# The LoRA branch of a fused pre-LN attention and dense layer: products of 128 rows in place of 64, and A times x in two column halves

## The chip, the cores and the metric

The kernel runs on all 8 cores of one Trainium2 chip, without any exchange between them. Each core has half of the tokens of one of four sequences (1024 rows of x) and computes its output rows alone; for the keys and values it also normalises and projects the 1024 rows of the other half. The metric is the device time in microseconds (us) of the slowest core, from one launch.

## The reference

Activations x are (4, 2048, 4096) in float32. Cut to what matters:

```python
x = x + attn(layernorm(x), wq, wk, wv, wo)      # 32 heads in 4 groups over 8 kv heads of 128, groups summed
xn = layernorm(x)
base  = xn @ kernel + bias                      # 4096 x 4096
A_eff = einsum('bn,nri->bri', gate, lora_A)     # 16 LoRAs of rank 32, gate is one-hot
B_eff = einsum('bn,nor->bor', gate, lora_B)
delta = (xn @ A_eff.T) @ B_eff.T + (xn @ lora_A_shared.T) @ lora_B_shared.T
out = x + base + delta
```

The gated LoRA and the shared one have rank 32 each. The kernel puts them together to rank 64: A_cat holds both A, B_cat both B.

## The kernel before

Each engine has a program of its own, written out by hand (sync_prog, scalar_prog, vector_prog, tensor_prog, gpsimd_prog), and they are tied by counting semaphores: `t_` is raised by TensorE, `a_` by ScalarE, `v_` by VectorE, `d_` by a DMA. Each engine works its list in order, and a wait holds all that stands behind it.

The stages on TensorE: first the normalised x is transposed (L683) and projected to K, V and Q (L689), interleaved with the attention of the heads before (scores L752, transposes L765, P times V L777). Then come 64 groups of 8 matmuls of the output projection (wo_mm, L824), whose results VectorE adds to xr, and the transposes of the second layernorm. These give xn2, in two halves of 512 tokens (`xn2[0]`, `xn2[1]`), with the 4096 features as 32 chunks (kc) of 128 partitions.

The last stage is the dense layer. Its output is cut into 8 column blocks (nb) of 512 and 8 token tiles (t) of 128, and each of these 64 output blocks has its PSUM bank (`cbank[t]`: psP0, psP1, psT, psO and the four banks of psS). `ker_quarter(nb, t, q)` multiplies 8 of the 32 chunks: xn2 is the stationary operand (128 by 128), the slice `kerb[j % 9]` of the kernel, j = 4 nb + q, streams (128 by 512), L851. `lora_mm(nb, t)` adds the LoRA part with one matmul into the same bank (L857): stationary Ax_bf, 64 rows by 128 tokens, streaming B_cat, 64 rows by 512 columns. VectorE adds bias and x to the result (L658, L666), and SyncE's queue writes it out.

The first column block is in another order. Its tiles 0 to 3 come first, quarter by quarter, with the last transposes `ln_t(23)` behind the second quarter. Then Ax is computed: for each half c of the tokens, 32 matmuls of A_cat (stationary, 128 rows by 64 columns) with xn2[c] into psS[0:64], L873. ScalarE copies each half to Ax_bf in bfloat16 (L490). When the first copy is there, TensorE adds the LoRA part of tiles 0 to 3. When the second is there, it goes on with tiles 4 to 7, whose banks are those of psS.

Where B_cat comes from: the gated half (s_tmpb, 32 rows of 4096) is loaded by SyncE's queue between the stores of x, after `store_xnew(6)`. The shared half (lbst, float32, turned into bfloat16 on the way) is loaded by GpSimd's queue behind slice 3 of the kernel. GpSimd's queue loads all the slices of the kernel (L962): slice 0 when the last P times V is done (`t_o` at 32), slices 1 to 8 while the last groups of the output projection end, all others when TensorE has used the buffer. The memory of Ax_bf is that of the two buffers vf0 and vf1 of the attention stage, and B_cat lies over buffers of P, PT and xr.

Of the kernel before, what the change touches and what calls it, by code (L numbers as in the profile page):

```python
# [8 lines left out]
BF16 = mybir.dt.bfloat16  # L9
AF = mybir.ActivationFunctionType  # L10
# [3 lines left out]
D = 4096  # L14
NH = 8
NKC = 32
TOWN = 1024
CH = 512
# [19 lines left out]
def own_group(h, what, c):  # L38

    return 32 + 6 * h + head_groups(h).index((what, c))  # L40
# [46 lines left out]
def build_nc():  # L87
# [14 lines left out]
    lbst = nc.dram_tensor("lbst", [32, D], F32, kind="ExternalInput").ap()  # L102
    out = nc.dram_tensor("out", [TOWN, D], F32, kind="ExternalOutput").ap()

    s_xnew = nc.dram_tensor("s_xnew", [TOWN, D], F32, kind="Internal").ap()
    s_tmpb = nc.dram_tensor("s_tmpb", [32, D], BF16, kind="Internal").ap()
    ident = nc.inline_tensor(np.eye(128, dtype=ml_dtypes.bfloat16), name="ident").ap()

    def sb(name, shape, dt, off_kib):
        return nc.alloc_sbuf_tensor_at(name, shape, dt, offset=SBUF_BASE + int(off_kib * KiB)).ap()  # L110
# [26 lines left out]
    stats = sb("stats", [128, 128], F32, 200.5)  # L137
    asm = sb("asm", [128, 8], F32, 201.25)
    vf = [sb("vf0", [128, CH], BF16, 201.5), sb("vf1", [128, CH], BF16, 202.5)]
    Ax_bf = sb("Ax_bf", [64, TOWN], BF16, 201.5)  # L140

    wos = [sb(f"wos{i}", [128, D], BF16, off) for i, off in enumerate((168, 176, 184, 50, 136, 128, 144, 160))]
    xr = [sb(f"xr{i}", [128, D], F32, off) for i, off in enumerate((64, 80, 64, 80, 96, 32, 96, 32))]
    x2tm = sb("x2tm", [128, D], BF16, 152)
    kerb = [sb(f"kerb{i}", [128, D], BF16, off) for i, off in enumerate((192, 168, 176, 184, 50, 136, 128, 144, 160))]
    B_cat = sb("B_cat", [64, D], BF16, 100)
    bias_sb = sb("bias_sb", [128, D], F32, 32)
    res = [sb(f"res{i}", [128, 512], F32, 112 + 2 * i) for i in range(8)]

# [1 line left out]
    psS = nc.alloc_psum_tensor("psS", [128, 2048], F32).ap()  # L151
# [5 lines left out]
    cbank = [psP[0], psP[1], psT, psO] + [psS[:, i * 512:(i + 1) * 512] for i in range(4)]  # L157
# [3 lines left out]
    A3 = A_cat.rearrange("p (kc r) -> p kc r", r=64)  # L161

    def x_buf(t):
        return t % 4 if t < 8 else t % 2
# [29 lines left out]
    with contextlib.ExitStack() as stx:  # L194
        sem = lambda nm: stx.enter_context(nc.semaphore(nm))
# [9 lines left out]
        d_xr = [sem(f"d_xr{i}") for i in range(8)]  # L205
        d_xnew = [sem(f"d_xnew{i}") for i in range(8)]
        d_ker = [sem(f"d_ker{i}") for i in range(9)]
        d_bcat = [sem("d_bcat0"), sem("d_bcat1")]
        d_bias = sem("d_bias")
        d_res = [sem(f"d_res{i}") for i in range(8)]  # L210
        d_out = [sem(f"d_out{i}") for i in range(8)]
# [3 lines left out]
        t_vt = sem("t_vt")  # L215
# [4 lines left out]
        t_ax = sem("t_ax")  # L220
# [10 lines left out]
        a_ax = sem("a_ax")  # L231
# [13 lines left out]
        def sync_prog(e):  # L245
            e.dma_start(out=idn[:, :], in_=ident).then_inc(d_idn, 16)
            e.dma_start(out=gate_b[:, :], in_=gate_bi).then_inc(d_gate, 16)

            for t in range(16):
                src = x_oth if t < 8 else x_own  # L250
                if t >= 4:
                    e.wait_ge(a_norm, t - 3 if t < 10 else t - 1)
                if t in (4, 5):
                    e.wait_ge(d_ring[t - 4], 16)
                if t == 6:
                    e.wait_ge(d_x[1], 32)
                if t == 8:
                    e.wait_ge(d_x[3], 32)
                e.dma_start(out=xb[x_buf(t)][:, :], in_=src[(t % 8) * 128:(t % 8 + 1) * 128, :]).then_inc(d_x[x_buf(t)], 16)

            e.wait_ge(t_grp, 32)
            for k in range(33):
                if k >= 2:
                    e.wait_ge(v_lora, k - 1)
                src = lat[k] if k < 16 else lbt[k - 16] if k < 32 else last
                e.dma_start(out=lraw[k % 2][:, :], in_=src).then_inc(d_lraw[k % 2], 16)
            e.wait_ge(v_lout, 2)
            e.dma_start(out=s_tmpb.rearrange("r (a c) -> (r a) c", a=4), in_=lout[:, :]).then_inc(d_tmp, 16)

            def load_xr(qt):  # L270
                e.dma_start(out=xr[qt][:, :], in_=x_own[qt * 128:(qt + 1) * 128, :]).then_inc(d_xr[qt], 16)

            def store_xnew(qt):
                e.wait_ge(v_wo, 8 * qt + 8)
                e.dma_start(out=s_xnew[qt * 128:(qt + 1) * 128, :], in_=xr[qt][:, :]).then_inc(d_xnew[qt], 16)

            e.wait_ge(t_grp, own_group(7, "V", 0) + 1)
            load_xr(0)
            load_xr(1)
            for qt in (0, 1):  # L280
                store_xnew(qt)
                e.wait_ge(a_norm, 17 + qt)
                e.wait_ge(d_xnew[qt], 16)
                load_xr(qt + 2)
            e.wait_ge(t_pt, 128)
            e.wait_ge(t_o, 32)
            load_xr(4)
            load_xr(5)
            store_xnew(2)
            store_xnew(3)  # L290
            for qt in (4, 5):
                store_xnew(qt)
                e.wait_ge(a_norm, 17 + qt)
                e.wait_ge(d_xnew[qt], 16)
                load_xr(qt + 2)
            store_xnew(6)
            e.wait_ge(a_norm, 23)
            e.wait_ge(d_xnew[6], 16)
            e.wait_ge(d_tmp, 16)
            e.dma_start(out=B_cat[0:32, :], in_=s_tmpb).then_inc(d_bcat[0], 16)  # L300
            store_xnew(7)
            e.wait_ge(a_norm, 24)
            e.wait_ge(d_xnew[7], 16)
            e.dma_start(out=bias_sb[:, :], in_=bias_b).then_inc(d_bias, 16)

            for idx in range(64):
                nb, t = divmod(idx, 8)
                e.wait_ge(v_out, idx + 1)
                e.dma_start(out=out[t * 128:(t + 1) * 128, nb * 512:(nb + 1) * 512],
                            in_=res[idx % 8][:, :]).then_inc(d_out[idx % 8], 16)  # L310
            for i in range(8):
                e.wait_ge(d_out[i], 128)

        def scalar_prog(e):
# [172 lines left out]
                load_res(idx)  # L487
            for c in range(2):
                e.wait_ge(t_ax, c + 1)
                e.activation(Ax_bf[:, c * CH:(c + 1) * CH], psS[0:64, c * 512:(c + 1) * 512], AF.Copy).then_inc(a_ax, 1)  # L490
            for idx in range(8, 64):
                load_res(idx)

# [174 lines left out]
        def tensor_prog(e):  # L668
# [185 lines left out]
                    op.then_inc(t_kq, 1)  # L854

            def lora_mm(nb, t):
                e.matmul(cbank[t], Ax_bf[:, t * 128:(t + 1) * 128], B_cat[:, nb * 512:(nb + 1) * 512],  # L857
                         start=False, stop=True).then_inc(t_c, 1)

            e.wait_ge(a_lt, 48)  # L860
# [7 lines left out]
                    ln_t(23, x2tm)  # L868
            e.wait_ge(v_lout, 3)
            e.wait_ge(a_lt, 64)  # L870
            for c in range(2):
                for kc in range(NKC):
                    op = e.matmul(psS[0:64, c * 512:(c + 1) * 512], A3[:, kc, :],  # L873
                                  xn2[c][:, kc * CH:(kc + 1) * CH], start=(kc == 0), stop=(kc == NKC - 1))
                op.then_inc(t_ax, 1)
            e.wait_ge(a_ax, 1)
            e.wait_ge(d_bcat[0], 16)
            e.wait_ge(d_bcat[1], 16)
            for t in range(4):
                lora_mm(0, t)  # L880
            e.wait_ge(a_ax, 2)
            for t in range(4, 8):
                for q in range(4):
                    ker_quarter(0, t, q)
                lora_mm(0, t)
            for idx in range(8, 64):
                nb, t = divmod(idx, 8)
                e.wait_ge(v_out, idx - 7)
                for q in range(4):
                    ker_quarter(nb, t, q)  # L890
                lora_mm(nb, t)

        def gpsimd_prog(e):
# [61 lines left out]
            for j in range(32):  # L955
                if j == 0:
                    e.wait_ge(t_o, 32)
                elif j < 9:
                    e.wait_ge(t_wo, 56 + j)
                else:  # L960
                    e.wait_ge(t_kq, j - 8)
                e.dma_start(out=kerb[j % 9][:, :], in_=ker[j // 4, j % 4]).then_inc(d_ker[j % 9], 16)  # L962
                if j == 3:
                    e.wait_ge(a_norm, 23)
                    e.wait_ge(d_xnew[6], 16)
                    e.dma_start(out=B_cat[32:64, :], in_=lbst).then_inc(d_bcat[1], 16)

        with nc.Block() as block:
            @block.sync
            def _(e):  # L970
                sync_prog(e)

            @block.scalar
            def _(e):
                scalar_prog(e)

            @block.vector
            def _(e):
                vector_prog(e)

            @block.tensor
            def _(e):
                tensor_prog(e)

            @block.gpsimd
            def _(e):
                gpsimd_prog(e)
# [57 lines left out]
```

## Time and profile before

| | |
|---|---|
| median of 3 runs | 1447.13 us (1447.06 to 1519.32) |
| profiled execution, its own time | 1448.93 us |
| its span, slowest core (core 0) | 1447.4 us |
| spans of all cores | 1439.5 to 1447.4 us |
| mean granted TensorE clock by core | 0.987 to 0.994 |
| busy: TensorE, its weight loads, VectorE, ScalarE, GpSimd | 95%, 48%, 42%, 26%, 6% |

The span runs from the first to the last instruction of a core in the profiled execution, and its own time also has what lies around that. All times in the rows below count from the start of the span. Matmuls overlap: one of 512 columns is shown with about 0.38 us, though the next starts earlier. So a run of n of them lasts n - 1 times their pitch, plus the duration of one. Some matmul records are missing from the trace, so a run of 32 may be shown as x31. The row PEld holds the loads of the stationary operand, which precede each matmul.

### The profile page before, as it was taken

What the parts mean: (1) busy time and instruction counts of PE and PEld (TensorE: products, weight loads), DVE (VectorE), ACT (ScalarE), POOL (GpSimd) and SP (SyncE); (2) the same over time, 40 slices, a digit from 0 to 9 for tenths busy, and PEclk for the clock granted to TensorE, in tenths of its full rate; (3) what the DMA queues carried; (4) which work ended last, traced back from release to release, by engine and by line L of the source; (5) the groups of instructions that cost most, each with busy time, mean ns of one, the idle gap of its engine ahead of it and who ended that gap; (6) DMA issues with size and microseconds to landing.
All of it is one profiled execution on the core that took longest, in us unless ns stands there. A gap on an engine that the chain in (4) does not pass through costs nothing.

```text
span 1447.4 us, 20476 instructions; the slowest of 8 cores (1439.5 to 1447.4 us)
## 1 busy us (share of the span) xinstructions
PE 1369.5 (95%) x7788; PEld 699.9 (48%) x7936; DVE 606.5 (42%) x867; ACT 369.4 (26%) x385; POOL 91.5 (6%) x141
## 2 busy tenths in 40 slices
PE   1669999998999999999999999999999999999999
PEld 1444554454555555555555555454444444444443
DVE  5561350021677776665555696731211111111111
ACT  3462431143333333333333346450000000000000
POOL 0000000011111110111100000010000000000000
PEclk9989999999999999999999999999999999999999
DMA  8989875499999998989984448799968477495410
GB/s 245 231 223 186 169 172 85 70 162 138 150 179 190 180 175 159 178 137 153 138 125 83 113 175 250 285 227 209 206 177 171 108 172 134 124 186 107 127 57 37
DMA packets 48142, 231.28 MB, mean 160 GB/s; under 512 B 5616, under 2 KB 5616, under 8 KB 34544
## 3 DMA queue, kind: packets, MB, share of 16 engines
q0 software_dynamic: 19632, 109.32, 50.6%
q1 hardware_dynamic: 19200, 103.86, 21.7%
q10 hardware_dynamic: 9216, 16.78, 4.4%
q8 instruction: 67, 1.10, 0.3%
q14 instruction: 27, 0.22, 0.0%
HBM read 305.44 MB, written 33.82 MB: 234 GB/s over the span
## 4 chain that ended last, share of the span: by engine, by line
PE 85%; DMA 9%; DVE 3%; issue 2%; ACT 1%; SPq 0%; DVEq 0%; POOL 0%; ACTq 0%; POOLq 0%
PE psP L689 36%; PE psS L851 15%; PE psP L851 7%; PE psP L824 4%; PE psT L765 4%; PE psS L752 4%; PE psO L777 4%; PE psT L851 3%; PE psO L851 3%; DMA xb<-x_oth 3%; DMA kerb<-ker 2%; PE psS L683 2%; DMA xr<-x_own 1%; DMA ring<-wv 1%; DVE stats L514 1%
## 5 line engine op out<-in xcount | busy, mean ns | idle before, releaser
L689 PE MATMUL psP<-xc,ring 128*128 128x512 bf16 x2472 | 574.1, 380 | 8.1 <-ACT xc L331 3.4
L689 PEld LDWEIGHTS psP<-xc,ring 128*128 128x128 bf16 x2560 | 245.0, 98 | 273.7 <-issue 4.9
L851 PE MATMUL psS<-kerb,xn2c 128*128 128x512 bf16 x1002 | 225.1, 379 | 1.2 <-issue 0.2
L556 DVE TENSOR_REDUCE asm<-psS 128x1 f32<-128x2048 f32 x64 | 146.5, 2289 | 90.3 <-PE psS L752 90.1
L412 ACT ACTIVATE P<-psS,asm 128x2048 bf16<-128x2048 f32 x64 | 125.9, 1968 | 169.8 <-DVE asm L556 148.4
L851 PEld LDWEIGHTS psS<-kerb,xn2c 128*128 128x128 bf16 x1024 | 97.6, 98 | 120.8 <-issue 7.5
L562 DVE COPY PT<-psT 128x1024 bf16<-128x1024 bf16 x128 | 88.4, 691 | 87.9 <-PE psT L765 87.9
L824 PE MATMUL psP<-wos,O_fm 128*128 128x512 bf16 x498 | 113.2, 379 | 2.4 <-DVE xr L610 1.7
L851 PE MATMUL psP<-kerb,xn2c 128*128 128x512 bf16 x501 | 112.8, 379 | 2.1 <-DMA kerb<-ker 1.5
L666 DVE TENSOR_TENSOR res<-res,psS 128x512 f32<-128x512 f32 x32 | 22.0, 688 | 171.8 <-PE psS L857 171.8
L683 PE MATMUL psS<-idn,xtm 128*128 128x128 bf16 x512 | 40.9, 253 | 53.7 <-ACT xtm L321 53.5
L514 DVE BATCH_NORM_STATS2 stats<-xb 128x6 f32<-128x512 f32 x128 | 77.4, 678 | 33.7 <-DMA xb<-x_oth 23.8
L765 PEld LDWEIGHTS psT<-idn,P 128*128 128x128 bf16 x1024 | 67.2, 98 | 32.5 <-issue 5.8
L765 PE MATMUL psT<-idn,P 128*128 128x128 bf16 x1024 | 78.0, 219 | 3.1 <-DVE PT L562 3.1
L851 PEld LDWEIGHTS psP<-kerb,xn2c 128*128 128x128 bf16 x512 | 48.8, 98 | 61.5 <-issue 5.1
L824 PEld LDWEIGHTS psP<-wos,O_fm 128*128 128x128 bf16 x512 | 49.2, 98 | 58.3 <-issue 3.3
L658 DVE TENSOR_TENSOR res<-res,bias_sb 128x512 f32<-128x512 f32 x64 | 43.8, 685 | 56.1 <-DMA bias_sb<-bias_b 37.1
L683 PEld LDWEIGHTS psS<-idn,xtm 128*128 128x128 bf16 x512 | 38.4, 116 | 56.8 <-issue 55.9
L321 ACT ACTIVATE xtm<-xb,stats 128x4096 bf16<-128x4096 f32 x16 | 60.8, 3800 | 12.1 <-DVE stats L507 9.5
L916 POOL DMA_DIRECT2D ring<-wq x48 | 42.7, 898 | 272.6 <-DMA ring<-wq 270.6
L851 PE MATMUL psT<-kerb,xn2c 128*128 128x512 bf16 x250 | 56.8, 379 | 0.3
L851 PE MATMUL psO<-kerb,xn2c 128*128 128x512 bf16 x251 | 56.7, 379 | 0.4 <-issue 0.2
(81 smaller groups left out, 868.5 us busy)
## 6 DMA issues: line engine op xcount, KB each, us to landing
ring<-wq POOLq DMA_DIRECT2D x64, 512.0 KB, 9.4
kerb<-ker POOLq DMA_DIRECT2D x32, 1024.0 KB, 24.3
xb<-x_oth SPq DMA_DIRECT2D x8, 2048.0 KB, 15.3
ring<-wk POOLq DMA_DIRECT2D x16, 1024.0 KB, 12.1
ring<-wv POOLq DMA_DIRECT2D x16, 1024.0 KB, 15.1
xb<-x_own SPq DMA_DIRECT2D x8, 2048.0 KB, 13.1
xr<-x_own SPq DMA_DIRECT2D x8, 2048.0 KB, 10.1
s_xnew<-xr SPq DMA_DIRECT2D x8, 2048.0 KB, 9.9
```

The source lines that it names most:

```text
L321: e.activation(dst, src, AF.Identity, scale=st(t, 4), bias=st(t, 5)).then_inc(a_norm, 1)
L412: e.activation(P[n % 2][:, :], psS[:, :], AF.Exp, bias=nmx[n % 2], accum_out=sexp[n % 2]).then_inc(a_exp, 1)
L514: op = e.bn_stats(st(t, 16 + 6 * k, 6), xb[x_buf(t)][:, k * 512:(k + 1) * 512])
L556: e.tensor_reduce(nmx[n % 2], psS[:, :], AX.X, ALU.max, negate=True).then_inc(v_max, 1)
L562: e.tensor_copy(PT3[:, half * 8:(half + 1) * 8, (m % 2) * 128:(m % 2 + 1) * 128], psT3).then_inc(v_pt, 1)
L683: op = e.transpose(psL[:, g * 1024 + k * 128:g * 1024 + (k + 1) * 128], src[:, kc * 128:(kc + 1) * 128], idn[:, :])
L689: op = e.matmul(psP[gid % 2], w[:, kc * 128:(kc + 1) * 128], x[:, kc * CH:(kc + 1) * CH], start=(kc == 0), stop=(kc == NKC - 1))
L752: op = e.matmul(psS[:, c * 512:(c + 1) * 512], q, kk[:, (c % 2) * CH:(c % 2 + 1) * CH], start=True, stop=True)
L765: op = e.transpose(psTb[:, k * 128:(k + 1) * 128], P[m % 2][:, blk * 128:(blk + 1) * 128], idn[:, :])
L777: op = e.matmul(psO[:, 0:256], v[:, (blk % 8) * 128:(blk % 8 + 1) * 128], PT3[:, blk, :], start=(blk == 0), stop=(blk == 15))
L824: op = e.matmul(psP[w % 2], O_fm[:, hh * TOWN + qt * 128:hh * TOWN + (qt + 1) * 128], wos[cb][:, hh * 512:(hh + 1) * 512], start=(hh == 0) ...
L851: op = e.matmul(cbank[t], xt[:, kc * CH + (t % 4) * 128:kc * CH + (t % 4 + 1) * 128], kerb[j % 9][:, k * 512:(k + 1) * 512], start=(kc == ...
```

## The change

Four edits belong together:

- Ax is kept in two tiles of 128 rows, Ax0 for tokens 0 to 511 (rows 0 to 63 hold Ax, 64 to 127 zero) and Ax1 for tokens 512 to 1023 (rows 64 to 127 hold Ax, 0 to 63 zero). GpSimd sets the zeros with two memsets ahead of slice 0 of the kernel, after the attention's transposes have read vf0 and vf1, and signals p_zero.
- B_cat gets 128 rows, with the 64 rows twice. Two more DMAs write the second copy, each directly behind the one that writes the first, on the same queue.
- The LoRA products read 128 rows. Their number stays.
- A times x: the loops over c and kc change places, and half 1 is written to partitions 64 to 127 of its bank. The 64 matmuls stay, but the two halves end together and not one after the other. The first LoRA product also waits for p_zero and for four DMAs in place of two.

```diff
-    Ax_bf = sb("Ax_bf", [64, TOWN], BF16, 201.5)
+    Ax_bf = [sb("Ax0", [128, CH], BF16, 201.5), sb("Ax1", [128, CH], BF16, 202.5)]
...
-    B_cat = sb("B_cat", [64, D], BF16, 100)
+    B_cat = sb("B_cat", [128, D], BF16, 100)
...
-        d_bcat = [sem("d_bcat0"), sem("d_bcat1")]
+        d_bcat = [sem(f"d_bcat{i}") for i in range(4)]
+        p_zero = sem("p_zero")
...
             e.dma_start(out=B_cat[0:32, :], in_=s_tmpb).then_inc(d_bcat[0], 16)
+            e.dma_start(out=B_cat[64:96, :], in_=s_tmpb).then_inc(d_bcat[2], 16)
             store_xnew(7)
...
                 e.wait_ge(t_ax, c + 1)
-                e.activation(Ax_bf[:, c * CH:(c + 1) * CH], psS[0:64, c * 512:(c + 1) * 512], AF.Copy).then_inc(a_ax, 1)
+                e.activation(Ax_bf[c][64 * c:64 * c + 64, :], psS[64 * c:64 * c + 64, c * 512:(c + 1) * 512], AF.Copy).then_inc(a_ax, 1)
...
             def lora_mm(nb, t):
-                e.matmul(cbank[t], Ax_bf[:, t * 128:(t + 1) * 128], B_cat[:, nb * 512:(nb + 1) * 512],
+                e.matmul(cbank[t], Ax_bf[t // 4][:, (t % 4) * 128:(t % 4 + 1) * 128], B_cat[:, nb * 512:(nb + 1) * 512],
                          start=False, stop=True).then_inc(t_c, 1)
...
-            for c in range(2):
-                for kc in range(NKC):
-                    op = e.matmul(psS[0:64, c * 512:(c + 1) * 512], A3[:, kc, :],
+            for kc in range(NKC):
+                for c in range(2):
+                    op = e.matmul(psS[64 * c:64 * c + 64, c * 512:(c + 1) * 512], A3[:, kc, :],
                                   xn2[c][:, kc * CH:(kc + 1) * CH], start=(kc == 0), stop=(kc == NKC - 1))
-                op.then_inc(t_ax, 1)
+                    if kc == NKC - 1:
+                        op.then_inc(t_ax, 1)
             e.wait_ge(a_ax, 1)
-            e.wait_ge(d_bcat[0], 16)
-            e.wait_ge(d_bcat[1], 16)
+            e.wait_ge(p_zero, 2)
+            for i in range(4):
+                e.wait_ge(d_bcat[i], 16)
...
                 if j == 0:
                     e.wait_ge(t_o, 32)
+                    e.wait_ge(t_vt, 24)
+                    e.memset(Ax_bf[0][64:128, :], 0.0).then_inc(p_zero, 1)
+                    e.memset(Ax_bf[1][0:64, :], 0.0).then_inc(p_zero, 1)
...
                     e.dma_start(out=B_cat[32:64, :], in_=lbst).then_inc(d_bcat[1], 16)
+                    e.dma_start(out=B_cat[96:128, :], in_=lbst).then_inc(d_bcat[3], 16)
```

## Rows read from the trace of the kernel before

**Rows 1.** The page: busy time of TensorE, and the chain that ended last.
```profile
PE 1369.5 (95%) x7788; PEld 699.9 (48%) x7936; DVE 606.5 (42%) x867; ACT 369.4 (26%) x385; POOL 91.5 (6%) x141
...
PE 85%; DMA 9%; DVE 3%; issue 2%; ACT 1%; SPq 0%; DVEq 0%; POOL 0%; ACTq 0%; POOLq 0%
```
**Rows 2.** All cores: span and granted TensorE clock, one of eight.
```profile
core 7: 1447.0 us, clock 0.987
```
**Rows 3.** TensorE's waits from 930 us: total, times, longest.
```profile
PE psP L851 <- DMA kerb<-ker: 1.5, 1, 1.5
```
**Rows 4.** Timeline of TensorE over an output block: start, length, count.
```profile
1062.85 7.08 PE L851 MATMUL psS<-kerb,xn2c 128*128 128x512 bf16 x32
1069.86 0.39 PE L857 MATMUL psS<-B_cat,Ax_bf 64*128 64x512 bf16 x1
1070.18 7.08 PE L851 MATMUL psS<-kerb,xn2c 128*128 128x512 bf16 x31
```
**Rows 5.** View of L857 (durations min/median/max in ns, first and last start; idle).
```profile
L857 PE MATMUL psS<-B_cat,Ax_bf x32: 386/386/387, 1011.2 to 1443.8; 64*128 64x512 bf16 x32
...
  issue: 25.8, 61
```
**Rows 6.** Timeline of TensorE from the last quarter before A.
```profile
982.27 3.61 PE L851 MATMUL psP<-kerb,xn2c 128*128 128x512 bf16 x16 [1.48 <-DMA kerb<-ker]
...
989.27 14.00 PE L873 MATMUL psS<-xn2c,A_cat 128*64 128x512 bf16 x64
1003.21 0.60 PE L857 MATMUL psP<-B_cat,Ax_bf 64*128 64x512 bf16 x2
...
1003.86 0.38 PE L857 MATMUL psO<-B_cat,Ax_bf 64*128 64x512 bf16 x1
1004.42 6.85 PE L851 MATMUL psS<-kerb,xn2c 128*128 128x512 bf16 x31 [0.19 <-issue]
```
**Rows 7.** The same timeline in the output projection.
```profile
942.52 13.98 PE L824 MATMUL psP<-wos,O_fm 128*128 128x512 bf16 x63
```
**Rows 8.** View of L873: its weight loads, durations in ns.
```profile
L873 PEld LDWEIGHTS psS<-xn2c,A_cat x64: 106/110/110, 989.3 to 1002.7; 128*64 128x64 bf16 x64
```
**Rows 9.** Timeline of ScalarE: the two copies of Ax.
```profile
996.46 0.59 ACT L490 ACTIVATE Ax_bf<-psS 64x512 bf16<-64x512 f32 x1 [20.05 <-PE psS L873]
1003.37 0.59 ACT L490 ACTIVATE Ax_bf<-psS 64x512 bf16<-64x512 f32 x1 [6.32 <-PE psS L873]
```
**Rows 10.** Two stretches: busy time by engine, granted clock, DMA share, GB/s.
```profile
945.00:982.30 37.30, 35.61 (x211) 18.02 (x213) 11.81 (x22) 15.53 (x13) 4.72 (x9) 1.00 0.99 202
1033.50:1443.80 410.30, 408.15 (x1812) 175.86 (x1848) 71.61 (x111) 0.00 (x0) 10.60 (x20) 1.00 0.59 130
```
**Rows 11.** Timeline of GpSimd: DMA issues of slices 0, 3, 7 and of B_cat.
```profile
878.83 0.53 POOL L962 DMA_DIRECT2D kerb<-ker  x1 [76.26 <-PE psO L777]
...
948.41 0.53 POOL L962 DMA_DIRECT2D kerb<-ker  x1 [1.20 <-PE psP L824]
951.96 0.51 POOL L966 DMA_DIRECT2D B_cat<-lbst  x1 [3.02 <-DMA s_xnew<-xr]
...
955.32 0.53 POOL L962 DMA_DIRECT2D kerb<-ker  x1 [1.20 <-PE psP L824]
```
**Rows 12.** Landing times (us): slices 0, 3, 7, then the two loads of B_cat.
```profile
kerb<-ker POOLq DMA_DIRECT2D x1, 1024.0 KB, 21.5
...
kerb<-ker POOLq DMA_DIRECT2D x1, 1024.0 KB, 33.7
...
kerb<-ker POOLq DMA_DIRECT2D x1, 1024.0 KB, 65.4
...
B_cat<-s_tmpb SPq DMA_DIRECT2D x1, 256.0 KB, 7.9
B_cat<-lbst POOLq DMA_DIRECT2D x1, 256.0 KB, 33.1
```
**Rows 13.** Timeline of VectorE in the first column block.
```profile
1017.86 0.68 DVE L666 TENSOR_TENSOR res<-res,psO 128x512 f32<-128x512 f32 x1
```

## Prediction

> **What bounds the kernel now.** I read the page first: the span is 1447.4 us, and the chain that ended last is 85% TensorE work, where the other engines and the DMA have the small rest [rows 1]. The list of all cores then says that no core stands out: core 7 ends at 1447.0 us, beside the slowest, core 0 at 1447.4, so a gain counts only if every core has it [rows 2]. All edits lie behind 957 us, and there the waits of TensorE list one stall for another agent, 1.5 us for a kernel slice (kerb<-ker, L851) [rows 3]. So the tail is TensorE's own row of instructions, and its time is their number times their pitch (start to start), not their duration.
>
> The pitch comes from the timeline of one output block [rows 4]. It holds 32 matmuls of L851 and one of L857. The 32 last 7.08 us including the 0.379 us of the last one, so the pitch is (7.08 - 0.379)/31 = 0.2162 us. The last of them starts at 1062.85 + 31 x 0.2162 = 1069.55, the LoRA product of L857 at 1069.86, which is 0.31 later, and the next block at 1070.18, 0.32 later again. Both steps should be 0.216. The view of L857 gives the same from afar [rows 5]: from its start at 1011.2 to that at 1443.8 lie 59 blocks, so 7.332 us each, where 33 pitches are 7.135: 0.197 us too much in each. The weight-load row of L857 stands idle for 0.42 us ahead of it, put down to "issue" and not to a semaphore, 25.8 us in 61 times [rows 5]. The weights aren't loaded under the running matmul, as elsewhere.
>
> Is it the shape (64 rows of 128)? Four L857 products stand one behind the other from 1003.21, the fourth at 1003.86: 0.217 apart, the usual pitch [rows 6]. So the cost isn't in the product, but in the change from the 128-row form to the 64-row form and back. Other causes are excluded by the groups of L824: they also wait for a semaphore, signal one and change their PSUM bank every 8 matmuls, yet 64 of them (63 recorded) take 13.98 us, (13.98 - 0.379)/63 = 0.216 [rows 7].
>
> **Part 1, the LoRA products.** With Ax0 and Ax1 of 128 rows and B_cat of 128 rows the form of L857 is that of L851. Their number stays 64. Of these 60 stand alone behind 32 others (four in block column 0, 56 in the other seven). The last has no block behind it. Gain: 59 x 0.197 + 0.1 = 11.7 us. Nothing else fills these gaps, so all of it is on the path.
>
> **Part 2, A times x.** Now 64 matmuls of 64 columns of the array go at (14.00 - 0.379)/63 = 0.2162 [rows 6], the pitch of 128 columns: what costs is the streaming of 512 columns (512/2.4 GHz = 0.213 us), not the width, and half of the array is unused. The change writes alternately to partitions 0 to 63 and 64 to 127 of two banks, so each pair can use both halves at once. The trace of before has no such pair, so I bound it: two at once is 32 x 0.2162 = 6.92 us, the nearest row, one after the other at the old pitch, is 13.84, and each excluding the other with its weight load is 0.379 + 0.110 = 0.489 a piece [rows 6, 8], 31.3 us. I take 6.92, because the two share neither columns nor banks and their weight loads of 0.110 us [rows 8] fit two in a pitch (0.220, so perhaps 0.1 us in all is lost). Where both outputs need the same columns this falls to 13.84.
>
> The copies to SBUF then lose their cover. Before, the first was done at 996.46 + 0.59 = 997.05 under the second half of A, and only the second showed: TensorE went on at 1004.42, 0.46 us behind its end at 1003.96 [rows 6, 9]. The first copy started 0.49 us behind the start of its last matmul (989.27 + 31 x 0.2162 = 995.97). Now: last pair starts at 995.97, copy 996.46 to 997.05, LoRA product at 997.05 + 0.46 = 997.51, four of them take 0.865, block 4 at 998.38. The second copy ends by 997.65 and is usable at 998.1, in time. Before, that block began at 1004.42: gain 6.0 us, of which the uncovered copy has already taken 1.2 (997.51 against 995.97 + 0.32).
>
> The rule nearest to this is in the Trainium skill, TensorE: Matmul & The Clock Gate, Part 3: three column tiles of 32 gave 2.38 times the speed, not 3. At that efficiency of 0.79 a pair would take an estimated 0.272 us and the total would be 1.8 us higher than by the ideal pair; no row here shows it.
>
> **Part 3, the second half of B_cat.** Two more DMAs. SyncE's copy of s_tmpb is issued just behind the first, ahead of store_xnew(7), and that queue then waits for the last output projection anyway. GpSimd's second copy of lbst stands ahead of slices 4 to 8 of the kernel. The engines are full: DMA share 0.99 and 202 GB/s from 945 to 982.3 us [rows 10]. Slice 3, issued at 948.41 [rows 11], lands 33.7 us later [rows 12], at 982.1, and is what TensorE waits for until 982.27 [rows 6]. The s_tmpb copy competes with it: 0.26 MB / 202 GB/s = 1.3 us later. Ends: 0 (it takes another engine's gap) and 7.9 us, the whole landing time of the first copy [rows 12]; I take 1.3, as the engines share by bytes. The lbst copy is behind slice 3 in its own queue; the first lands at 951.96 + 33.1 = 985.1 [rows 11, 12], 3.0 us behind slice 3, so the second at about 985.1 + 1.3 + 3.0 = 989.4, against the need at 997.5. Cover 8 us. Slice 7 lands at 955.32 + 65.4 = 1020.7 [rows 11, 12], with both copies 1025.0; its use moves from 1033.5 + 3 x 8 x 0.2162 = 1038.7 to about 1032. Cover 7 us, and each us beyond it would be one of stall.
>
> **Part 4, at nothing.** Two memsets on GpSimd ahead of slice 0, issued at 878.83 [rows 11], and t_vt at 24 is past, since its transposes precede the last P V groups. GpSimd computes nothing in the trace; nearest is VectorE's 0.69 us for twice the elements [rows 13]. Slice 0 lands after 21.5 us [rows 12] at 900 and is used at 958. So 0 up to 58 us of delay cost nothing. VectorE's backlog at the start of the stage (output 3 added at 1017.86 [rows 13]) is waited for by block 11, four blocks behind 1026: no stall. Zero rows are multiplied, which costs no pitch.
>
> **Sum.** On the profiled execution's 1448.93 us (span 1447.4, 1.5 around it): -11.7 - 6.0 + 1.3 = -16.4, so 1432.5; it is 1.8 above the median of the runs shown, hence 1447.1 - 16.4 = **1430.7 us**, 1.1% less.
>
> **Rivals.**
> (a) A's pairs don't overlap. For: L873 alone shows it can fill its row at 0.216 with half the width, none shows two at once. Then A stays at 13.84, both copies are open (block 4 at 1005.08, not 1004.42): -11.7 + 0.7 + 1.3 gives 1437.4. Chance 0.15.
> (b) The 0.197 us aren't the form but belong to the LoRA product itself, so the change doesn't do what it says: -6.0 + 1.3, 1442.4. Against: the four in a row and L824 [rows 6, 7]. 0.04.
> (c) Slower than before: the two column places of A exclude each other, so that weight load, matmul and the next weight load stand in line (0.489). Place: between 989 and 1020. 31.3 - 13.84 = +17.5, and +0.7 + 1.3 - 11.7 = +7.8: 1454.9. It is slower from a pitch of (13.84 + 9.7)/64 = 0.37 on. For: between unlike forms the weight load does wait, 0.42 us [rows 5]. Against: both places have the same form of 128 by 64. 0.04. With only the gap of a change of form, 0.32 each, it is 20.5 us and 1444.0. 0.03.
> (d) The pairs overlap at three quarters of the ideal gain, or slice 3 lands later by up to 4 us: 1432 to 1435. It is in the range of the forecast.
> (e) The tail runs without its small pauses and the granted clock falls. From 1033.5 to 1443.8 it is 1.00 with matmuls at full pitch [rows 10], and the pauses are 0.2 us in 7.3, so I give it 0.02; 4% less over 450 us would eat the gain. The Trainium skill, TensorE: Matmul & The Clock Gate, Part 1 has a limit of 13/16 where three cores of a die run dense matmuls; this stretch at 1.00 doesn't bear it out.
>
> **How the numbers follow.** Forecast with (d) 0.72, (a) 0.15, (b) 0.04, (c) with its milder case 0.07, (e) 0.02. The forecast's own bounds are 1427 (slice 3 not later, copies shorter, cores alike) to 1435. The range reaches to (a): 1426.5 to 1438.5, and leaves 0.13 out. The bound of 2%, about what a measurement of this kernel can tell from no change, is 1418.2 and 1476.1: 0.02 faster, 0.96 within, 0.02 slower.
>
> **What would show it.** Part 1: block starts 7.13 us apart, no 0.42 us idle of weight loads ahead of L857. Part 2: A's 64 matmuls in about 7 us, ScalarE's two copies back to back, a wait of some 1.2 us of TensorE for them. Part 3: the wait for slice 3 at 1.5 to 3 us. I am wrong if A's pitch stays 0.216 or more, if the steps beside L857 remain, or if a slice 4 to 8 or B_cat lands late.

## The result and the profile after

The kernel after takes 0.9877 of the time of the kernel before (95% interval 0.9848 to 0.9905): 1428.8, 1429.1 and 1429.8 us, against 1447.1. The median of all of its timed runs is 1473.8 us (before, in the same comparison, 1459.8), which lies outside the forecast range of 1426.5 to 1438.5, because two of the four had a whole die at a granted clock of about 0.92 to 0.94; the comparisons below leave such runs out. A second measurement of the same kernel gave 1429.6 us and 0.9891 (0.9875 to 0.9907).

The profiled execution took 1428.81 us, with core 2 the slowest at 1427.3. First TensorE's timeline of it: start, length, then count. It answers to [rows 4] and [rows 6].

```profile
987.10 7.10 PE L876 MATMUL psS<-xn2c,A_cat 128*64 128x512 bf16 x64
995.65 0.59 PE L860 MATMUL psP<-B_cat,Ax 128*128 128x512 bf16 x2 [1.45 <-ACT Ax L493]
996.08 0.38 PE L860 MATMUL psT<-B_cat,Ax 128*128 128x512 bf16 x1
996.30 0.38 PE L860 MATMUL psO<-B_cat,Ax 128*128 128x512 bf16 x1
996.51 7.07 PE L854 MATMUL psS<-kerb,xn2c 128*128 128x512 bf16 x32
1003.42 0.38 PE L860 MATMUL psS<-B_cat,Ax 128*128 128x512 bf16 x1
1003.63 7.07 PE L854 MATMUL psS<-kerb,xn2c 128*128 128x512 bf16 x32
1010.54 0.38 PE L860 MATMUL psS<-B_cat,Ax 128*128 128x512 bf16 x1
```

Three things stand there. The 64 matmuls of A take 7.10 us and not 14.00. TensorE then waits 1.45 us for ScalarE's copy, a wait that wasn't there before. And the steps beside the LoRA product are gone: the next block starts 0.21 us behind it (1003.42 to 1003.63), and blocks follow each other at 7.12 us (1003.42 to 1010.54).

The view of L860 (durations in ns, first and last start) with the idle time ahead of it answers to [rows 5]. The 25.8 us in 61 times have become one entry.

```profile
L860 PE MATMUL psS<-B_cat,Ax x32: 379/379/379, 1003.4 to 1423.6; 128*128 128x512 bf16 x32
...
  issue: 1.9, 1
  ACT Ax L493: 1.5, 1
```

From 1003.4 to 1423.6 lie 59 blocks of 7.122 us; before they were 7.332. ScalarE's two copies, which answer to [rows 9], now stand back to back:

```profile
994.29 1.21 ACT L493 ACTIVATE Ax<-psS 64x512 bf16<-64x512 f32 x2 [18.77 <-PE psS L876]
```

The memsets that the change put ahead of A cost TensorE nothing. GpSimd's timeline shows the two memsets at 0.52 us each ahead of slice 0 (used 77 us later), and both loads of the shared half of B_cat; it answers to [rows 11].

```profile
879.09 0.52 POOL L964 MEMSET Ax<- 64x512 bf16 x1 [75.91 <-PE psO L780]
879.66 0.52 POOL L965 MEMSET Ax<- 64x512 bf16 x1
880.14 0.53 POOL L970 DMA_DIRECT2D kerb<-ker  x1
...
950.34 0.51 POOL L974 DMA_DIRECT2D B_cat<-lbst  x1 [2.30 <-DMA s_xnew<-xr]
950.84 0.50 POOL L975 DMA_DIRECT2D B_cat<-lbst  x1
```

The two stretches of [rows 10] are here (busy by engine, then granted clock, DMA share and GB/s):

```profile
945.00:980.20 35.20, 34.99 (x210) 17.73 (x210) 11.15 (x21) 15.24 (x11) 4.74 (x9) 1.00 0.98 213
1033.50:1423.00 389.50, 389.50 (x1807) 176.54 (x1805) 73.33 (x114) 0.00 (x0) 10.07 (x19) 1.00 0.58 137
```

One measure serves for all that follows: the stretch from A's first matmul to the end of the span. It leaves out the first 980 us, which vary by core and execution (A starts between 981.4 and 989.3 us before and between 977.9 and 987.1 after, though nothing ahead of it was taken out). Before it is 1447.4 - 989.3 = 458.1 us, after 1427.3 - 987.1 = 440.2 us, on each of the eight cores to 0.2. So the change is worth 17.9 us from A on. Of the whole, the two ratios give 17.8 and 15.8 us (0.0123 and 0.0109 of 1447.1), so up to 2 us may be lost ahead of A; nothing here settles that.

### The profile page after: what moved, and what is told of

It is laid out like the page before. It is cut to its first block, busy times and chain, and to the rows that moved or that the text cites. A ratio compares the mean times of both kernels' runs of the same rounds, so it can differ in the third digit from the quotient of the medians.

```text
span 1427.3 us, 20632 instructions; the slowest of 8 cores (1417.9 to 1427.3 us)
## 1 busy us (share of the span) xinstructions
PE 1360.2 (95%) x7936; PEld 702.5 (49%) x7936; DVE 606.2 (42%) x867; ACT 369.8 (26%) x385; POOL 93.7 (7%) x144
## 4 chain that ended last, share of the span: by engine, by line
PE 87%; DMA 7%; DVE 3%; ACT 1%; issue 1%; SPq 0%; DVEq 0%; POOL 0%; ACTq 0%; POOLq 0%
PE psP L692 37%; PE psS L854 15%; PE psP L854 7%; PE psP L827 5%; PE psT L768 4%; PE psS L755 4%; PE psO L780 4%; PE psO L854 4%; PE psT L854 4%; DMA xb<-x_oth 3%; DMA kerb<-ker 2%; PE psS L686 2%; DMA ring<-wv 1%; DVE stats L517 1%; DMA xr<-x_own 1%
## 5 line engine op out<-in xcount | busy, mean ns | idle before, releaser
L692 PE MATMUL psP<-xc,ring 128*128 128x512 bf16 x2560 | 586.6, 380 | 2.8 <-ACT xc L334 2.8
L854 PE MATMUL psS<-kerb,xn2c 128*128 128x512 bf16 x1024 | 226.2, 379 | 0.0
L854 PEld LDWEIGHTS psS<-kerb,xn2c 128*128 128x128 bf16 x1024 | 100.4, 98 | 120.7
L854 PE MATMUL psP<-kerb,xn2c 128*128 128x512 bf16 x512 | 113.4, 379 | 0.2 <-DMA kerb<-ker 0.2
L768 PEld LDWEIGHTS psT<-idn,P 128*128 128x128 bf16 x1024 | 67.2, 98 | 32.4 <-issue 5.8
L854 PEld LDWEIGHTS psP<-kerb,xn2c 128*128 128x128 bf16 x512 | 49.9, 98 | 60.4 <-issue 0.7
L508 DVE RECIPROCAL stats<-stats 128x1 f32<-128x1 f32 x24 | 3.9, 163 | 125.6 <-ACT stats L320 123.3
L854 PE MATMUL psO<-kerb,xn2c 128*128 128x512 bf16 x256 | 57.0, 379 | 0.0
```

The lines of the kernel that those rows point to most:

```text
L692: op = e.matmul(psP[gid % 2], w[:, kc * 128:(kc + 1) * 128], x[:, kc * CH:(kc + 1) * CH], start=(kc == 0), stop=(kc == NKC - 1))
L768: op = e.transpose(psTb[:, k * 128:(k + 1) * 128], P[m % 2][:, blk * 128:(blk + 1) * 128], idn[:, :])
L854: op = e.matmul(cbank[t], xt[:, kc * CH + (t % 4) * 128:kc * CH + (t % 4 + 1) * 128], kerb[j % 9][:, k * 512:(k + 1) * 512], start=(kc == ...
```

## The experiments

Eight kernels ran, four in each of two groups. The kernels of a group shared their runs of the kernel before.

**LoRA products alone.** The loops of A go back to their old order.

```diff
-            for kc in range(NKC):
-                for c in range(2):
+            for c in range(2):
+                for kc in range(NKC):
                     op = e.matmul(psS[64 * c:64 * c + 64, c * 512:(c + 1) * 512], A3[:, kc, :],
                                   xn2[c][:, kc * CH:(kc + 1) * CH], start=(kc == 0), stop=(kc == NKC - 1))
```

> The kernel after, but with the two loops of A times x in their old order (all of half 0, then all of half 1). Half 1 still goes to partitions 64 to 127, so the LoRA products have 128 rows. Measure: from the first A matmul to the end of the span, 458.1 us before and 440.2 us after on every core. If the change of form costs 0.2 us a block, the blocks take 7.122 us, A takes 13.8 us, and this stretch is 458.1 - 59 x 0.210 - 0.1 = 445.6, plus up to 0.3 for the copy of half 1: 445.6 to 445.9; time about 0.9915 of before. Rival, the blocks are shorter only because of something in the order of A: 458, ratio 1.00.

Measured: 1434.2 us, ratio 0.9919 (0.9899 to 0.9938), stretch 1431.7 - 986.85 = 444.9 us. The blocks alone give 59 x 0.210 = 12.4 us of the 17.9. The stretch is 0.8 us shorter than I expected, and the timeline says where:

```profile
986.85 13.17 PE L876 MATMUL psS<-xn2c,A_cat 128*64 128x512 bf16 x64
999.95 0.60 PE L860 MATMUL psP<-B_cat,Ax 128*128 128x512 bf16 x2
1000.39 0.38 PE L860 MATMUL psT<-B_cat,Ax 128*128 128x512 bf16 x1
1000.60 0.38 PE L860 MATMUL psO<-B_cat,Ax 128*128 128x512 bf16 x1
1000.95 7.07 PE L854 MATMUL psS<-kerb,xn2c 128*128 128x512 bf16 x32
```

A takes 13.17 us, not 14.00. Cut into single microseconds (the counts are A's matmuls that touch each one), the trace shows what happens where half 0 gives way to half 1, at 993:

```profile
991.00:992.00 1.00, 1.00 (x6) 1.00 1.00 217
992.00:993.00 1.00, 1.00 (x7) 1.00 0.96 219
993.00:994.00 1.00, 1.00 (x10) 1.00 1.06 182
994.00:995.00 1.00, 1.00 (x6) 1.00 0.99 191
```

Ten matmuls in the one and six or seven in the others: the first ones of the second column place ran beside the last ones of the first, by an estimate from the time saved 0.83/0.216 = some 4 of them.

**A times x alone.** The kernel before, with the new order and places. ScalarE brings half 1 back to the old rows.

```diff
+            for kc in range(NKC):
+                for c in range(2):
+                    op = e.matmul(psS[64 * c:64 * c + 64, c * 512:(c + 1) * 512], A3[:, kc, :], ...)
...
-                e.activation(Ax_bf[:, c * CH:(c + 1) * CH], psS[0:64, c * 512:(c + 1) * 512], AF.Copy)
+                e.activation(Ax_bf[:, c * CH:(c + 1) * CH], psS[64 * c:64 * c + 64, c * 512:(c + 1) * 512], AF.Copy)
```

> The kernel before, with only A times x in alternating column halves; ScalarE brings half 1 back to rows 0 to 63 of the old tile, so the LoRA products keep 64 rows and B_cat stands once, without memsets or further DMAs. If two column places run at once, A takes 7.1 us, the uncovered copy costs 1.2 to 1.5, and the stretch from A to the end is 458.1 - 6.9 + 1.2 to 1.5 = 452.4 to 452.7 with blocks of 7.332 us; ratio about 0.996. Rival, the pairs only overlap because of the 128-row products behind them or not without the second tile: 458 to 459.

Measured: 1440.6 us, ratio 0.9959 (0.9944 to 0.9975), stretch 1438.5 - 986.2 = 452.3 us, so 5.8 less than before. TensorE's timeline of it:

```profile
986.19 7.10 PE L873 MATMUL psS<-xn2c,A_cat 128*64 128x512 bf16 x64
994.34 0.59 PE L857 MATMUL psP<-B_cat,Ax_bf 64*128 64x512 bf16 x2 [1.04 <-ACT Ax_bf L490]
...
995.29 7.08 PE L851 MATMUL psS<-kerb,xn2c 128*128 128x512 bf16 x32
1002.30 0.39 PE L857 MATMUL psS<-B_cat,Ax_bf 64*128 64x512 bf16 x1
1002.62 7.08 PE L851 MATMUL psS<-kerb,xn2c 128*128 128x512 bf16 x32
```

The halves run at once with the old products too, and those keep their steps of 0.32 us. The two parts add up to 12.4 + 5.8 = 18.2, against 17.9. The 0.3 us between them lie in one place: from A to block 4 it is 9.10 us here (986.19 to 995.29) and 9.41 after (987.10 to 996.51), where three more waits stand ahead of the first product.

**The same order in one column place.** This tells the place from the alternation of banks and streams.

```diff
-                    op = e.matmul(psS[64 * c:64 * c + 64, c * 512:(c + 1) * 512], A3[:, kc, :],
+                    op = e.matmul(psS[0:64, c * 512:(c + 1) * 512], A3[:, kc, :],
```

ScalarE's copy of half 1 reads from the same place, in a second line that isn't shown.

> The kernel after, with both halves of A times x written to partitions 0 to 63 of their banks (same order of the loops, same column place); ScalarE moves half 1 to rows 64 to 127. If it is the two disjoint column places that run at once, A takes 13.8 us and the stretch from A to the end is 440.2 + 6.9 = 447.1; ratio 0.993. Rival, alternating the PSUM bank or the streamed half is what gives the gain: A 7.1 us and 440.2, ratio 0.9877.

Measured: 1437.0 us, ratio 0.9932 (0.9912 to 0.9952), stretch 1436.7 - 989.9 = 446.8 us. A's row is that of before to the last digit. So the order alone gives nothing, and the two places alone, in the old order, gave 0.83 us; the gain needs both. The uncovered copy is still there:

```profile
989.93 14.00 PE L876 MATMUL psS<-xn2c,A_cat 128*64 128x512 bf16 x64
1005.08 0.59 PE L860 MATMUL psP<-B_cat,Ax 128*128 128x512 bf16 x2 [1.15 <-ACT Ax L493]
```

**A 64-row product in mid block.** It puts the change of form where there is no end of an accumulation and no signal.

```diff
+            def zero_mm(nb, t):
+                r = 64 if t < 4 else 0
+                e.matmul(cbank[t], Ax_bf[t // 4][r:r + 64, (t % 4) * 128:(t % 4 + 1) * 128],
+                         B_cat[r:r + 64, nb * 512:(nb + 1) * 512], start=False, stop=False)
...
                     ker_quarter(nb, t, q)
+                    if q == 1:
+                        zero_mm(nb, t)
```

> The kernel after, with one more product of 64 rows in each of 60 blocks, behind its second quarter; it multiplies the half of Ax0 or Ax1 that is zero, so it adds nothing, starts or ends no accumulation and signals nothing. If the form costs, wherever it stands and whatever its flags, a block grows by 0.216 + 0.20 = 0.41 to 0.43 us to 7.54, and the stretch from A to the end is 440.2 + 60 x 0.42 = 465.4; time about 1454, ratio 1.005. Rival, the 0.2 us belonged to the product that closes the accumulation and signals: 440.2 + 60 x 0.216 = 453.2, ratio 0.997.

Measured: 1454.2 us, ratio 1.0053 (1.0036 to 1.007), stretch 1452.9 - 987.2 = 465.7 us against 465.4 expected and 453.2 for the rival. Each of the 60 products costs 25.5/60 = 0.425 us, 0.209 more than a pitch. The timeline shows both products in one block, the 64-row one (L865) and the 128-row one (L860):

```profile
1064.24 0.38 PE L860 MATMUL psS<-B_cat,Ax 128*128 128x512 bf16 x1
1064.45 3.62 PE L854 MATMUL psS<-kerb,xn2c 128*128 128x512 bf16 x16
1068.00 0.39 PE L865 MATMUL psS<-B_cat,Ax 64*128 64x512 bf16 x1
1068.32 3.63 PE L854 MATMUL psS<-kerb,xn2c 128*128 128x512 bf16 x16
1071.78 0.38 PE L860 MATMUL psS<-B_cat,Ax 128*128 128x512 bf16 x1
```

From 1068.00 to 1068.32 are 0.32 us again, while the product that closes the block takes 0.21 (1064.24 to 1064.45). The loads of weights show the same: an idle stretch ahead of L865 and one behind it, and none at L860.

```profile
1068.00 0.09 PEld L865 LDWEIGHTS psS<-B_cat,Ax 64*128 64x128 bf16 x1 [0.42 <-issue]
1068.32 3.13 PEld L854 LDWEIGHTS psS<-kerb,xn2c 128*128 128x128 bf16 x16 [0.23 <-issue]
1071.57 0.10 PEld L860 LDWEIGHTS psS<-B_cat,Ax 128*128 128x128 bf16 x1
```

**The kernel after once more**, unchanged.

> The kernel after itself, unchanged, as the yardstick for the other three on the same chip. Ratio 0.987 to 0.989; from the first A matmul to the end of the span 440.2 us. It also tells whether the start of A, which lay at 977.9 to 987.1 us by core after and at 981.4 to 989.3 before, differs by the change (nothing ahead of A was taken out) or by execution: in the first case it is again about 5 us earlier on the average than in the one profile of before, in the second anywhere between.

Measured: 1429.6 us, ratio 0.9891 (0.9875 to 0.9907). The stretch is 1427.4 - 987.3 = 440.1 us. A starts at 983.7 us on the average of the cores (978.5 to 987.3), between the 981.9 of the first profile of after and the 986.9 of before: the early part varies by execution, and I count none of it for the change.

**The second half of B_cat by VectorE.**

```diff
-            e.dma_start(out=B_cat[64:96, :], in_=s_tmpb).then_inc(d_bcat[2], 16)
-                    e.dma_start(out=B_cat[96:128, :], in_=lbst).then_inc(d_bcat[3], 16)
+            e.wait_ge(d_bcat[0], 16)
+            e.wait_ge(d_bcat[1], 16)
+            e.tensor_copy(B_cat[64:128, :], B_cat[0:64, :]).then_inc(v_dup, 1)
             add_bias(0)
```

> The kernel after, with the second half of B_cat copied from the first by VectorE (one copy of 64 by 4096, while it waits for the bias) in place of the two further DMAs. If these delay slice 3 of the kernel by 1.3 us as predicted, slice 3 lands about 1 us sooner after its issue and the stall of TensorE for it (0 to 0.8 us by core after) goes: at most 0.8 us, ratio 0.987. Rival, they delay nothing that counts: the same stall within its spread and the same ratio as the kernel after. From A to the end 440.2 in both cases; 440.0 if fewer waits ahead of the first LoRA product count.

Measured: 1428.9 us, ratio 0.9885 (0.9869 to 0.99), which can't be told from the kernel after in the same group. The copy took 1.22 us on an idle VectorE:

```profile
980.59 1.22 DVE L665 COPY B_cat<-B_cat 64x4096 bf16<-64x4096 bf16 x1 [19.35 <-DMA B_cat<-lbst]
```

Slice 3 lands 31.1 us behind its issue on the average of the cores (28.3 to 33.5), against 33.0 (31.3 to 35.1) in the kernel after of the same group: 1.9 sooner, the way that I expected. But other profiles overlap. With the two DMAs it is 32.4 in the first profile of the kernel after; without them it is 31.5 in "A times x alone" and 33.1 in the kernel before.

The stall for slice 3 is 0 to 1.2 us by core (two cores of eight have one), mean 0.25. With the two DMAs it is 0 to 0.8 (mean 0.28) in one profile of the kernel after and 0 to 2.8 (mean 0.87) in the other. Without them, in the kernel before, it is 0 to 1.8 (mean 0.91), and in "A times x alone" no core has one. This is inconclusive: it neither shows nor excludes a cost of about 1 us.

**Fulfilled waits first.**

```diff
-            e.wait_ge(a_ax, 1)
             e.wait_ge(p_zero, 2)
             for i in range(4):
                 e.wait_ge(d_bcat[i], 16)
+            e.wait_ge(a_ax, 1)
```

> The kernel after, with TensorE's waits for p_zero and the four loads of B_cat, all long fulfilled, ahead of the wait for the first copy of Ax and not behind it. After, the first LoRA product starts 0.77 us behind the end of that copy, where before it was 0.46. If the five fulfilled waits behind the copy's wait cost time each, this falls to about 0.4 and the stretch from A to the end to 439.8. Rival, the delay is the second copy's or the engine's own: 440.2 as after. The time can't tell these apart, the trace can.

Measured: 1428.1 us, ratio 0.9882 (0.9864 to 0.9899), stretch 1425.7 - 986.15 = 439.55 us, 0.65 less than after and 0.25 less than I expected. TensorE's row and ScalarE's:

```profile
994.07 0.59 PE L860 MATMUL psP<-B_cat,Ax 128*128 128x512 bf16 x2 [0.83 <-ACT Ax L493]
```
```profile
993.34 1.21 ACT L493 ACTIVATE Ax<-psS 64x512 bf16<-64x512 f32 x2 [19.24 <-PE psS L876]
```

The first copy ends at 993.34 + 0.59 = 993.93, and the product starts 0.14 us later, where I expected about 0.4. After, it was 995.65 - 994.88 = 0.77 with five waits in between (0.68 in four cores). With the two waits of "A times x alone" it is 0.36 to 0.37, and with the four of the kernel with VectorE's copy 0.57 or 0.66 by core. So each fulfilled wait that stands behind the late one costs TensorE 0.11 to 0.13 us.

**A ahead of the last quarter.** This came out of the wait of 1.45 us: the quarter can cover the copies.

```diff
+            def a_times_x():
+                e.wait_ge(v_lout, 3)
+                e.wait_ge(a_lt, 64)
+                ...
                 if q == 1:
                     ln_t(23, x2tm)
+                if q == 2:
+                    a_times_x()
```

> The kernel after, with A times x ahead of the last quarter of tiles 0 to 3 and not behind it. The quarter (6.9 us) then covers the two copies, and slice 3 of the kernel is needed 7 us later. If the uncovered copies are the rest of the cost, TensorE's wait of 1.5 us for them goes, and the stall for slice 3 too (0 to 0.8 us): from the last transposes of the second layernorm to the end of the span 456.3 us after becomes 454.5 to 454.8; ratio about 0.986 to 0.9865. Rival, the wait comes back in another place (a form change more, VectorE's late start): 456.3 and 0.9877.

Measured: 1426.6 us, ratio 0.9869 (0.9854 to 0.9885), the fastest version of all, 3.0 us below the kernel after in the same group; the two intervals overlap by a little, so here the trace has to tell. TensorE has no wait for another agent from 930 us to the end in the slowest core, and none of the eight cores has one for the copies or for slice 3:

```profile
970.63 1.95 PE L686 MATMUL psS<-idn,x2tm 128*128 128x128 bf16 x32
972.42 3.62 PE L854 MATMUL psP<-kerb,xn2c 128*128 128x512 bf16 x16
975.88 1.89 PE L854 MATMUL psT<-kerb,xn2c 128*128 128x512 bf16 x8
977.60 1.89 PE L854 MATMUL psO<-kerb,xn2c 128*128 128x512 bf16 x8
979.42 7.10 PE L868 MATMUL psS<-xn2c,A_cat 128*64 128x512 bf16 x64
986.45 3.63 PE L854 MATMUL psP<-kerb,xn2c 128*128 128x512 bf16 x16
...
993.37 0.59 PE L860 MATMUL psP<-B_cat,Ax 128*128 128x512 bf16 x2
```

From the last transposes to the end it is 1425.0 - 970.6 = 454.4 us, against 456.3 after and 454.5 to 454.8 expected. The gain of 1.9 us is the wait for the copies, 1.45, and the stall for slice 3 with the little around it.

## Why the prediction was right or wrong

**The number.** By the ratio it lies inside the range: 1447.1 x 0.9877 = 1429.3, forecast 1430.7. By the median of all runs, 1473.8, it lies outside, and the step that failed there is the start of the sum, with rival (e). I added the change to 1447.1 us and gave a fall of the granted clock a chance of 0.02, because one profiled execution stood at 1.00 [rows 10]. I looked for a fall only as an effect of this change, though the table of before had a run at 1519.32 us. In this comparison two of the four of the kernel after took 1519.8 and 1518.4 us, with one die at 0.92 to 0.94, and two of the four of the kernel before took 1519.3 and 1472.4. So it comes with and without the change; what brings it stays open, as no trace shows such an execution. In the profiled execution of the kernel after the clock didn't fall: 1.00 over 389.5 us in which TensorE has no pause left.

The limit of 13/16 that the prediction cited from the Trainium skill, TensorE: Matmul & The Clock Gate, Part 1 isn't borne out by that row. Other executions come close to it: three of the kernel before, among the runs that the experiments share, have a die at a mean of 0.81 to 0.84 (13/16 is 0.81) and took 1696 to 1717 us. A chance of 0.02 was too low for a kernel with such executions.

**Part 1, the change of form: right.** Forecast 11.7 us, measured 12.4. A block lost 0.210 and not 0.197 us; I had taken the pitch as 0.2162 where 7.122/33 = 0.2158. Rival (b) is excluded by the product in mid block, which pays 0.32 where it stands, without closing or signalling anything, while the closing 128-row product pays none. The Trainium skill, TensorEngine Tiling (Array Packing), Key Properties says that a change of the tiling mode drains TensorE. The trace agrees: the weight loads stand idle for 0.42 us ahead of the 64-row product and 0.23 us behind it, and about 0.1 us is lost on each side. That these are the drain itself is argued and not shown.

**Part 2, two column places at once: right in mechanism, and half a microsecond off.** A takes 7.10 us (forecast 6.92 to the start of the next slot). With one place for both it takes 14.00, so rivals (a) and (c) fall. A pair costs what one did, a factor of 14.00/7.10 = 1.97. That is more than the efficiency of three narrower tiles that the prediction cited from the Trainium skill, TensorE: Matmul & The Clock Gate, Part 3 would give.

The delay of 0.46 us behind the copy was a misreading. The row of block 4 in [rows 6] is x31 with 0.19 us idle ahead of it: its first record is missing, so the block began one pitch earlier, at 1004.20. Core 1 of the same profile has all 32:

```profile
1000.43 0.59 ACT L490 ACTIVATE Ax_bf<-psS 64x512 bf16<-64x512 f32 x1 [6.32 <-PE psS L873]
...
1000.93 0.38 PE L857 MATMUL psO<-B_cat,Ax_bf 64*128 64x512 bf16 x1
1001.27 7.07 PE L851 MATMUL psS<-kerb,xn2c 128*128 128x512 bf16 x32
```

There the block starts 0.25 us behind the copy's end (1001.02), and 0.34 behind the product before it, where the change of form alone takes 0.32. So the second copy was all but covered before. After, the product starts 0.77 us behind the first copy, because five waits stand in line behind it, three of them added by the change. The two errors work in one direction: from A to block 4 it was 14.93 us before (986.34 to 1001.27) and not 15.15, and it is 9.41 after (987.10 to 996.51) and not 9.11. The gain is 5.5 us and not 6.0.

**Part 3, the further DMAs: not borne out, and open.** I charged 1.3 us for a later slice 3. The landing times of the pair within one group differ by 1.9 us in that direction, but the profile of the kernel before, without these DMAs, is as late as those with them. The stalls lie within each other's spread: 0.4 to 3.4 us between the cores that have one in the kernel with the product in mid block, where nothing ahead of A was changed. The bytes were counted right; that slice 3 is late by as much as they take was an argument, not a row. After, TensorE waits for no slice behind slice 3 in any of the eight cores.

**Part 4: right.** The memsets took 1.04 us together under a cover of 58. They lie at 879 us and the loads of B_cat at 950, so the prediction's remark that all edits lie behind 957 us holds for TensorE's alone.

**The sum.** For the stretch from A to the end I forecast 11.7 + 6.0 = 17.7 us; measured are 12.4 + 5.5 = 17.9. That the forecast came so close is in part luck: Part 1 was 0.7 us too low and Part 2 0.5 too high. The 1.3 lie ahead of it. The ratio of 1430.7 to 1447.1 is 0.9887, and both measured intervals hold it, but they also hold the sum without the 1.3.

## What to carry to other kernels

Where a short or narrow matmul stands between full ones, look at the idle time of the weight loads ahead of it and behind it, put down to "issue": each change of form costs about 0.1 us on either side here, and padding the operand to the common form with zeros took that away. Matmuls of 64 columns can go in pairs at the price of one if they write to different halves of the partitions and alternate, but then both results end together; put other matmuls behind them, so that the copy out of PSUM is covered. Place waits that are long fulfilled ahead of the one that will be late. Before a short idle time is taken for a delay, look whether the row lacks a record, and read the same place on another core. Look at the spread of all runs of the kernel before, too, not only at its profiled execution.

## What the hardware showed unexpectedly

- Matmuls of one column place start beside those of the other even where the code has all of one ahead of all of the other: 13.17 us in place of 14.00, which is by estimate about 4 matmuls of overlap at the seam.
- A fulfilled wait on a semaphore costs TensorE 0.11 to 0.13 us when it stands behind the wait that is late (0.14, 0.37, 0.57 or 0.66, and 0.68 or 0.77 us with none, two, four and five of them).
- The change to A's form of 128 rows by 64 columns costs as much as that to 64 rows: after, the last eight matmuls of L854 ahead of A start at 985.28, so A's slot is at 985.28 + 8 x 0.2158 = 987.01, and A starts at 987.10.
- VectorE copies 64 by 4096 bfloat16 from one half of the partitions to the other in 1.22 us, beside TensorE's matmuls.
